# Another order for the first loads of an eight-core recommendation tower: the first couple's tables first, gather ids behind them, constants after they land

## What was changed

`row_of` is asked for ahead of the first couple's ids on the ScalarE queue. `idx` moves on the SyncE queue from the first place to behind the first couple's four table transfers. `consts` and `ctx_t` are issued by ScalarE only once these four transfers have landed; since it is ScalarE's own instruction stream, all that it does later stands behind this wait too.

```diff
         @block.sync
         def _(sp):
-            sp.dma_start(idx[:, :, :], ids_in).then_inc(ids_loaded, 16)
             for n in range(len(LOOKED_COUPLES)):
+                if n == 1:
+                    sp.dma_start(idx[:, :, :], ids_in).then_inc(ids_loaded, 16)
                 if n:
                     load_looked_ids(sp, n)
                 for k in (2 * n, 2 * n + 1):
...
         @block.scalar
         def _(act):
+            act.dma_start(row_of[:, :], row_of_in).then_inc(row_of_loaded, 16)
             load_looked_ids(act, 0)
-            act.dma_start(row_of[:, :], row_of_in).then_inc(row_of_loaded, 16)
+
+            act.wait_ge(tables_loaded[0], 64)
             act.dma_start(consts[:, :], consts_in).then_inc(consts_loaded, 16)
             act.dma_start(ctx_t[:, :], ctx_in).then_inc(ctx_loaded, 16)
```

## The computation

```python
e = jnp.stack([tbl_0[ids[:, 0]], ..., tbl_39[ids[:, 39]]], axis=1)      # 2048 x 40 x 64
p, q = e[:, rowidx], e[:, colidx]                                        # 780 pairs i < j
z = jnp.einsum('bie,fie,bif->bi', p, L0_rec_param, q)
h = jnp.concatenate([z, dense_ctx], axis=1)
h = jnp.maximum(h @ W_top1 + b_top1, 0.0)                                # 796 -> 512
h = jnp.maximum(h @ W_top2 + b_top2, 0.0)                                # 512 -> 256
y = h @ W_top3                                                           # 256 -> 1
```

## Baseline

| | |
|---|---|
| time, median of 3 runs | 202.65 us (202.36 to 202.70) |
| the profiled execution's own time | 204.29 us |
| its span, slowest core (3) | 202.7 us |
| spans of the eight cores | 198.0 to 202.7 us |
| TensorE busy | 191.4 us (94%) |
| VectorE busy | 140.8 us (69%) |
| GpSimd busy | 95.4 us (47%) |
| one-hots, VectorE L324, 40 | 24.5 us, each 473 to 815 ns (median 803) |
| wait before the first one-hot | 8.8 us, ended by `row_of` |
| wait of the first looked-up multiply | 5.8 us, ended by the first couple's tables; it starts at 11.97 us |
| wait of the first gather | 5.3 us, ended by `idx`; it starts at 6.66 us |
| granted TensorE clock, 5 us stretches from 0 | 1.00, 0.95, 0.50, 0.86, 1.00, ... |

### Its profile

One profiled execution on the slowest core, in us unless ns is written; L12 is line 12 of the kernel. 1 busy time (PEld: TensorE's weight loads), 2 busy tenths in 40 slices (PEclk: granted clock), 3 DMA queues, 4 the chain that ended last, 5 costly groups with the idle time before them and its releaser, 6 DMA issues.

```text
span 202.7 us, 4067 instructions; the slowest of 8 cores (198.0 to 202.7 us)
## 1 busy us (share of the span) xinstructions
PE 191.4 (94%) x1494; PEld 117.4 (58%) x1494; DVE 140.8 (69%) x141; ACT 14.3 (7%) x34; POOL 95.4 (47%) x125
## 2 busy tenths in 40 slices
PE   6269999979999999999999999999999999999995
PEld 5047446635665555566555556666555566668582
DVE  0099999957877778877777897878788978880000
ACT  2000000100000000010000000010000100010032
POOL 0699899889888888899888000000000000000000
PEclk9958999999999999999999999999999999999999
DMA  3899960214397676574345432323331000000000
GB/s 47 203 180 270 265 229 17 63 39 116 23 334 226 172 212 178 186 232 156 89 126 126 110 101 64 97 80 83 99 107 52 2 3 0 2 3 0 0 0 3
DMA packets 13148, 21.76 MB, mean 107 GB/s; under 512 B 2709, under 2 KB 2854, under 8 KB 13128
## 3 DMA queue, kind: packets, MB, share of 16 engines
q1 hardware_dynamic: 10758, 19.13, 32.7%
q0 software_dynamic: 1920, 1.97, 5.3%
q10 hardware_dynamic: 450, 0.40, 1.4%
HBM read 21.48 MB, written 0.00 MB: 106 GB/s over the span
## 4 chain that ended last, share of the span: by engine, by line
PE 89%; DMA 4%; another core or an unknown queue 3%; SPq 1%; ACT 1%; issue 1%; ACTq 0%
PE T L402 46%; PE z L416 21%; PE T L366 9%; PE T L441 6%; DMA looked_tables<-tbl 4%; PE turn L378 3%; PE turn L366 2%; PE T L470 2%; PE z L423 1%; SPq L230 1%; PE T L476 1%; ACT pT L282 0%; PE z L428 0%; ACT h L309 0%
## 5 line engine op out<-in xcount | busy, mean ns | idle before, releaser
L349 DVE TENSOR_TENSOR prod<-T,pT 128x1024 f32<-128x1024 f32 x100 | 116.1, 1218 | 31.8 <-PE T L402 22.6
L402 PE MATMUL T<-pT,w 64*128 64x256 f32 x800 | 97.8, 389 | 1.2 <-ACT pT L282 1.2
L402 PEld LDWEIGHTS T<-pT,w 64*128 64x128 f32 x800 | 74.3, 186 | 29.5 <-issue 23.7
L259 POOL DMA_INDIRECT stage<-tbl,idx x60 | 57.6, 961 | 14.7 <-POOL space L266 9.0
L416 PE MATMUL z<-prod,consts_sb 128*32 128x512 f32 x384 | 46.2, 598 | 0.0
L266 POOL TENSOR_TENSOR space<-space 128x240 f32<-128x240 f32 x60 | 37.2, 620 | 1.1
L324 DVE TENSOR_SCALAR onehot<-looked_ids_sb,row_of_sb 125x512 f32<-125x512 int32 x40 | 24.5, 689 | 8.8 <-DMA row_of_sb<-row_of 8.8
L366 PE MATMUL T<-onehot,looked_tables 125*64 125x256 f32 x128 | 18.3, 426 | 6.2 <-DMA looked_tables<-tbl 5.8
L416 PEld LDWEIGHTS z<-prod,consts_sb 128*32 128x32 f32 x384 | 10.0, 109 | 22.3 <-issue 22.3
L366 PEld LDWEIGHTS T<-onehot,looked_tables 125*64 125x64 f32 x128 | 10.0, 152 | 14.8 <-issue 13.5
L282 ACT COPY pT<-turn 128x256 f32<-128x256 f32 x16 | 6.0, 372 | 104.5 <-PE turn L378 70.3
(11 more groups left out here) (19 smaller groups left out, 13.0 us busy)
## 6 DMA issues: line engine op xcount, KB each, us to landing
w<-param SPq DMA_DIRECT2D x50, 256.0 KB
looked_tables<-tbl SPq DMA_DIRECT2D x10, 224.0 KB
w_sb<-w SPq DMA_DIRECT2D x7, 256.0 KB, 3.6
looked_ids_sb<-looked_ids SPq DMA_DIRECT2D x4, 256.0 KB
stage<-tbl,idx POOLq DMA_INDIRECT x60
w_sb<-w SPq DMA_DIRECT2D x1, 512.0 KB
looked_tables<-tbl SPq DMA_DIRECT2D x10, 26.0 KB
looked_ids_sb<-looked_ids ACTq DMA_DIRECT2D x1, 256.0 KB, 6.3
```

Source lines behind the costliest of these rows:

```text
L259: pool.indirect_dma_start(out=stage[:, n, c, x, :], out_offset=None, in_=tables[f][:, :], in_offset=bass.IndirectOffsetOnAxis(ap=idx[:, c, ...
L349: dve.tensor_tensor(prod[:, b % PROD_RING, half, :, :, :], T_slot(h).rearrange("p (t v n) -> p t v n", t=2, v=UNITS_PER_HALF), couples_of( ...
L402: mm = pe.matmul(T_slot(h)[:, UNIT * t + B * v:UNIT * t + B * (v + 1)], w[rows, b % W_RING, cols], pT[rows, couple, :], start=True, stop=True)
```

## On the chip

Change in run time: -0.94%.

The changed kernel took 200.25 us, the median of 19 runs, against 202.36 us for 19 runs of the kernel before: a ratio of 0.9906, 95% interval 0.9882 to 0.9929. That is 1.9 us (0.0094 x 202.36) faster. A launch ends with its slowest core. The executions also give every core's span: averaged over the cores they fell from 199.4 to 197.1 us, and the slowest core's, averaged over executions, from 200.8 to 198.8 us (for the kernel before, these are the executions taken beside the experiments).

A forecast was written before the change was run, and what follows sets the result against it. The prediction took the landing of the first small inputs, not the volume moved, as the limit. From 202.65 us it took 1.6 for an earlier first one-hot and 0.4 for shorter one-hots: 200.7 us, range 199.2 to 202.3.

The forecast's parts named there:

- an earlier first one-hot: At VectorE's start: the slowest core's first one-hot comes at 8.3 to 9.2 us instead of 10.27; 1.6 us in the sum.
- one-hots less disturbed by GpSimd: VectorE's forty one-hots: 3 us without GpSimd's work beside them may save 0.3 to 0.7 us; 0.4 us in the sum.
- The frame: On every core: the end is the first one-hot plus about 191 us, so starting 1 us earlier is worth 1 us.
- stay off the path: GpSimd's gathers: they begin 4 to 5 us later at no cost, the first gathered couple being turned only at 38.1 us.
- The step that failed: ScalarE's queue at the start: with row_of ahead, the ids alone decide the first one-hot, gaining 1.1 to 2.0 us.
- The term for GpSimd's overlap: VectorE's one-hots: long ones overlap GpSimd's work; 3 us without it may save 0.3 to 0.7 us.
- holding the constants back: ScalarE's queue: constants aren't needed until 38.1 us and ScalarE's first copy is at 17.9 us; no time in the sum.
- The strongest way to a slower kernel: On one core, tables hold looked-up ids beyond 11 us and VectorE stalls for the second couple's ids: some 203.6 us.

## Looking back

### Why the prediction was right, and where its terms were wrong

200.7 us was forecast, with a range of 199.2 to 202.3, and 200.25 us was measured. The sum took 1.6 us for an earlier first one-hot and 0.4 us for one-hots less disturbed by GpSimd. Measured were about 1.0 and 1.3 us: the cores' mean span fell by 2.3 us, of which the shorter one-hots are 1.3 us (24.6 less 23.3) and the earlier start is the rest (an estimate; the two profiled executions alone show 8.62 - 6.98 = 1.6 us of it, but the one before was 0.3 us slower and the one after 0.4 us faster than their kernels' average). That the two errors nearly cancel is luck.

The frame held. The prediction said that a core's end is its first one-hot plus about 191 us, since VectorE makes forty one-hots without a gap ahead of its first product. After the change 168.5 us still lie behind the start of the fifth couple's multiplies, on the fastest core (195.2 us) and the slowest (198.0 us), as before; from the first one-hot it is now 189.3 to 190.0 us on seven cores, less by the shorter one-hots. The frame was read from two cores that weren't the slowest. The slowest of that execution, core 3, took 192.4 us from its first one-hot (10.27 to 202.7 us), 170.0 of them behind the fifth couple, so some 1.5 us of its lateness had nothing to do with the start. The gathers were to begin 4 to 5 us later and stay off the path. In the traced execution they began at 8.45 to 11.67 us where they had begun at 5.52 to 7.71, 3.1 us later in the mean, and no core's chain that ended last holds one.

The main cause of the gain is the one line that moves `idx`, the ids of the gathers, behind the first couple's tables. With that move taken back out of the change, the kernel took 202.06 us, a ratio of 0.998 to the kernel before. With that move alone, seven of eight cores ended at 197.4 us in the mean, where the whole change gave 196.7 and the kernel before 199.7 in their profiled executions. The kernel with that move alone was no faster all the same: its median was 205.71 us, for one late core in three of four executions. The move acts in two ways of about one microsecond each:

- **Shorter one-hots.** GpSimd's first gather starts after VectorE's first one-hot and no longer ahead of it. A one-hot alone costs 0.40 us, one beside the gathers some 0.61 to 0.63. The forty took 24.5 to 24.8 us before and 23.2 us in the mean with gathers held back by a wait and `idx` left in front, so the time of the gathers' start does this, whatever the place of `idx`. The whole change gave 22.9 to 23.7 us.
- **Earlier one-hots.** With gathers that start at about the same time, `idx` in front put the first one-hot at 8.16 us in the mean, `idx` behind the tables at 6.98 us. Between 2 and 4 us the queues moved 116 GB/s in the former and 198 GB/s in the latter.

The step that failed is the cause given for the earlier start: "The change puts row_of ahead, so the ids alone decide", for 1.1 to 2.0 us. The ids did decide then, on all cores, but that order alone made them come later. With `row_of` first as the only edit the kernel took 202.22 us (0.9981, 0.9955 to 1.0007), and the mean first one-hot moved from 8.62 to only 8.27 us: the 1.2 us of waiting for `row_of` went, and the ids landed at about 8.2 us in the mean where they had landed at 7.32. They were asked for 0.6 us later, and `idx` landed ahead of them: the first gather began at about 4 us where it had begun at 5.5 to 7.7. The prediction counted the late request and the tables as the ids' rivals and left out the one transfer whose removal mattered. Once `idx` is out of the way, the other two edits seem to be worth something: with the move of `idx` alone the mean start was 7.85 us, with all three edits 6.98. Which of the two, the runs don't tell.

The term for GpSimd's overlap had the right mechanism and too small a size: 0.3 to 0.7 us forecast for 3 us without gathers, about 1.3 us measured. Six or seven one-hots fit into the 1.9 to 3.2 us that VectorE now has to itself, and at 0.40 in place of 0.61 us they save 1.3 to 1.5 us.

The prediction gave no time to holding the constants back, since they aren't needed early. Alone, this gave a ratio of 0.9991 (0.9964 to 1.0019), which agrees.

The strongest way to a slower kernel was to be that the tables hold the looked-up ids back and VectorE stalls for the second couple's. A little of it was seen: on core 6 VectorE stood still for 0.37 us until these ids had landed. That core was the slowest of its execution, and its fifth couple started 22.57 us after its first one-hot, against 20.85 to 21.48 us on the others. TensorE waited 1.15 us there for a copy by ScalarE; how much of the difference the pause made is open.

The real danger was another, and the prediction didn't have it. When the first gather meets a VectorE that is already making one-hots back to back, it may get no turn until VectorE pauses. With `idx` moved alone this happened in the profiled execution: one gather took 13.87 us in place of 1.1, the one-hots beside it only 15.92 us, and the core ended at 206.6 us. With the whole change and the gathers held 3 us longer the kernel took 209.94 us, with four of eight first gathers blocked. With `idx` in front and the gathers held as late as in the whole change, the median was 203.27 us, for one late core in five of ten executions; a blocked gather is the likely cause there, not a traced one. Why the whole change mostly escapes, its first gathers taking 1.1 to 1.4 us, is open. They come 1.9 to 3.2 us after the first one-hot; with `idx` moved alone they came 2.3 to 3.7 us after it, and six passed while two, at 2.8 and 3.0 us, were blocked.

### What to carry to other kernels

When a load at the start of a kernel is late, look at everything that is in flight beside it, in other queues too: putting a tiny load ahead in its queue mostly passed the wait on, and taking 40 KB out of the way of half a megabyte brought the start forward by about a microsecond. If VectorE and GpSimd share the start of a kernel, price VectorE's instructions by those that ran alone and those that ran beside GpSimd, and then ask what happens to whichever begins second. A delay of GpSimd that shortens VectorE's work by a microsecond can cost seven (206.6 us for the core, against a mean of 199.4 in the kernel before) when GpSimd's first gather finds no gap. Look at more than one execution too: the mean over the cores can fall while the slowest core gets worse.

### What the runs showed of the hardware

- A 125 x 512 one-hot lasts 476 to 486 ns when VectorE has its way, one every 0.40 us; beside GpSimd's gathers and the small additions between them most last about 803 ns, one every 0.61 us. Which of the two slows them wasn't separated.
- An indirect gather of 128 rows that otherwise takes 0.96 to 1.6 us stood for 2.80 to 13.87 us, on six of the 32 cores of the four traces in which gathers begin behind the one-hots. VectorE made one-hots without a gap meanwhile, and each time the gather ended 0.96 to 0.98 us after the last one-hot ahead of VectorE's next pause. The Trainium skill, SBUF — State Buffer, section "Who interferes with whom", says that VectorE in a two-port mode and GpSimd exclude each other for the whole of an instruction and that the first to issue wins. No row tells in which mode the one-hots run. The traces agree in kind on both sides: one-hots of 803 ns in place of 476 to 486 beside running gathers, and a blocked gather beside running one-hots. They differ in that the gather was passed over by up to some thirty further instructions, and not by one.
- The rate of the first microseconds depends on what is asked for first: 110 to 127 GB/s from 2 to 4 us, in the mean of the cores, in the five kernels with `idx`, 128 rows of 320 bytes, in front; 159 GB/s with it behind the tables as the only edit, and 198 and 203 GB/s in the two kernels with the whole change. Whether the small rows or their place in the order is the reason wasn't tried.
